# Loading attention's first head, a mask tile and four bias tiles in the last projection block of a float32 transformer layer

## The chip, the cores and the metric

The kernel runs on one core of a Trainium2 chip. The metric is the device time of one execution in microseconds (us). The core's engines work side by side and meet only at semaphores: TensorE (PE, matmuls; PEld is its weight load), VectorE (DVE), ScalarE (ACT), GpSimd (POOL) and SyncE (SP), which here only issues DMAs. SP and ScalarE each have a DMA queue of their own; both use the same 16 DMA engines.

## The reference

Two layers on `x` of 4 sequences x 1024 tokens x 512 channels, all in float32:

```python
# layer 0: low-rank response, gated by a pooled gate
x = x + strength * ((x @ basis) @ basis.T[:, :R] @ resp_w.T + resp_b + safety_bias)
# layer 1
x = _ln(x) * (1.0 + scale) + shift                     # scale, shift from the timestep
q, k, v = x @ Wq + bq, x @ Wk + bk, x @ Wv + bv        # 16 heads of 32
scores = einsum('bhqd,bhkd->bhqk', q / sqrt(32), k) + attention_bias
scores = where(src_mask, -inf, scores)
ctx = softmax(scores) @ v
x = x + (ctx @ Wo + bo)
x = x + (_gelu2((_ln(x) * g2 + beta2) @ W1 + b1) @ W2 + b2)   # 2048 hidden
```

`attention_bias` is a full 4 x 16 x 1024 x 1024 float32 tensor (268 MB), read once.

## The kernel before, in words

Four stages follow each other, each with instruction streams per engine written out by hand and a barrier at its end (`Scope.close`, reached once every engine's stream has ended): `conditioning` (gate, basis, splitting of Wq, Wk, Wv), `projections`, `attention`, `feed_forward`. Results pass between stages through scratch tensors in DRAM. Matmul operands are split in a high and a low part (float32r), and a product is three matmuls.

`projections` goes through eight blocks of 512 tokens (`NBLK`). In a block's `slot`, TensorE makes twelve outputs of twelve 512-column matmuls each: four tiles of q, four of k, four of v (`output`, L689). ScalarE evicts each q and k tile as `out_f` and `out_hi`, VectorE makes `out_lo`, and SP stores both parts twice to `q_scratch` and `k_scratch` (L557, L560), 256 KB per issue; then come four v stores (L566). In the same slot the next block's normalised input `y`, its transposed halves `xm_hi` and `xm_lo`, and the copy `xo` with the output bias are made (none in the last block). ScalarE turns four mask tiles per block from bytes to bf16 and stores them by its own queue (L735). GpSimd converts Wo into two parts after its last front (L618, L620). SP's stream ends with waits for all stores (L584 to L588).

`attention` works on 512 tiles of 128 queries x 1024 keys: 64 heads (batch x head) of 8 tiles (`NQT`), in groups of four heads (32 tiles). Per tile: TensorE makes the score (L1040), GpSimd adds the mask tile to the bias tile (L1022; for row 3 of each head TensorE adds the mask instead, L1044), VectorE joins score and bias and takes the maximum (L1182), ScalarE takes the exponential (L1120), TensorE transposes (L1059), and the matmuls with v of the previous head stand between (L1073). The score of tile j+3 is issued ahead of the transposes of tile j; there are two score banks. SP's order is written by `group`: the bias ring has 16 buffers, and the load of tile j waits until the exponential of tile j-16 is done. `load_head` loads k and q of one head (512 KB each, L947, L948), in one of two buffers. In the first group heads 0 and 1 are loaded at tile 0 of each, the later ones ahead of the bias of tile 6 of that head (`r == NQT - 2`). The eight mask tiles of a batch stay resident; the first batch's are loaded one behind each of head 0's bias tiles, v (in four pieces) behind head 1's.

At attention's end SP loads the context tiles 0 and 1 of the first feed-forward block into `keep["cx"]` (`load_context`, four DMAs per tile, L1235), and then stores the last four heads' contexts. `feed_forward` projects the context with Wo tile by tile (`project`, L1429), adds `xo`, normalises, and goes through W1 and W2. In its front, SP issues b2, the residual block, two pieces of W1, then the context tiles 2 and 3. ScalarE takes `high_cx(0)`, `high_cx(1)`, the high part of the first weight piece (L1535), `high_cx(2)` (L1541), the next piece, `high_cx(3)`; VectorE makes the low parts in the same order (L1596, L1600) and adds the projection to the residual (`attended`, L1607). `project(2)` waits for `attended(0)`.

Of the kernel before, what the change touches and what calls it, by code (L numbers as in the profile page):

```python
# [32 lines left out]
P = 128  # L33
# [16 lines left out]
NPROB = 4  # L50
SCORES_AHEAD = 3
# [71 lines left out]
def conditioning(nc, io, keep, scratch):  # L123

    with ExitStack() as ctx:
# [43 lines left out]
        wraw = k.sb("wraw", [P, 2, D * 2])  # L169
# [227 lines left out]
        def _(dve):  # L397
# [70 lines left out]
            link(dve.tensor_copy(keep["m4"][:, :, :], p_uv[:, :].rearrange("p (c n) -> p c n", c=KC)))  # L468

def projections(nc, io, keep, scratch):

    with ExitStack() as ctx:
        k = Scope(nc, ctx, "a_")
        x, x_in = keep["x"], keep["x_in"]
        wo_raw = k.sb("wo_raw", [P, KC, D])
# [3 lines left out]
        y = k.sb("y", [P, NT, D])  # L481
        xo = k.sb("xo", [P, NT, D])
# [3 lines left out]
        xm_hi = [k.sb(f"xm_hi{i}", [P, KC, TB], F32R) for i in range(2)]  # L486
        xm_lo = [k.sb(f"xm_lo{i}", [P, KC, TB], F32R) for i in range(2)]
        out_f = k.sb("out_f", [P, 2, TB])
# [53 lines left out]
        def _(sp):  # L542
# [35 lines left out]
            sp.dma_start(wo_raw[:, :, :], io["L1_cond_Wo"].rearrange("(c p) n -> p c n", p=P)).then_inc(wo_in, 16)  # L578
# [13 lines left out]
        def _(pool):  # L592
# [24 lines left out]
            pool.wait_ge(wo_in, 16)  # L617
            pool.tensor_copy(keep["wo"][0][:, :, :], wo_raw[:, :, :]).then_inc(wo_hi, 1)  # L618
            pool.wait_ge(wo_hi, 1)
            pool.tensor_tensor(keep["wo"][1][:, :, :], wo_raw[:, :, :], keep["wo"][0][:, :, :].bitcast(F32), ALU.subtract).then_inc(wo_lo, 1)  # L620

        @block.tensor
        def _(pe):
# [10 lines left out]
            def features(n):  # L634
                pe.wait_ge(xt_set, KC * (n + 1))
                at_least(pe, feat_set, n)
                for c in range(KC):
                    last = pe.matmul(p_feat[c * R:(c + 1) * R, :], keep["m4"][:, c, 0:R], xt[:, c, :], start=True, stop=True)
                last.then_inc(part_ps, 1)
# [87 lines left out]
        def _(act):  # L727
# [42 lines left out]
            def slot(m, par, last):  # L770
                for i in range(NOUT):
                    if i < NQK:
# [7 lines left out]
                        act.activation(out_f[:, i % 2, :], p_out[i % 3][:, :], ACT.Identity, bias=bias, scale=(scale, 1.0)[side])  # L780
# [19 lines left out]
        def _(dve):  # L800
# [51 lines left out]
            def slot(m, par, last):  # L852
                for i in range(NOUT):
# [5 lines left out]
                    if i < NQK:  # L859
                        dve.wait_ge(qk_act, NQK * m + i + 1)  # L860
                        r = i % RING
                        dve.tensor_tensor(out_lo[:, r, :], out_f[:, i % 2, :], out_hi[:, r, :].bitcast(F32), ALU.subtract).then_inc(qk_lo, 1)
# [14 lines left out]
def attention(nc, io, keep, scratch):  # L877
# [5 lines left out]
    with ExitStack() as ctx:  # L883
        k = Scope(nc, ctx, "b_")
        q = k.sb("q", [P, 2, S], F32R)
        key = k.sb("key", [P, 2, S], F32R)
        val = k.sb("val", [P, NKC, P])
        bias = k.sb("bias", [P, NBIAS, S])
        mask = k.sb("mask", [P, NQT, S], BF16)
# [854 lines left out]
```

## Time and profile before

| | us |
|---|---|
| median of 3 runs | 2310.36 (2309.72 to 2310.64) |
| the profiled execution | 2310.12 |
| its span (first to last instruction) | 2308.3 |

| engine | busy us in the span | share |
|---|---|---|
| PE (matmul) | 2232.5 | 97% |
| PEld | 1683.0 | 73% |
| DVE | 1574.7 | 68% |
| ACT | 1250.0 | 54% |
| POOL | 1167.0 | 51% |

By the timelines, conditioning and the first front run to about 92 us, projections to 411 us, attention's first load is issued at 415.6 us, its last matmul lies at 1466 us, and feed_forward goes from 1470 us to the end. The DMA moved 538 MB, 233 GB/s on average over the span. Busy shares are averages over stages; an idle stretch is read from a timeline (what stood still, how long, and what ended it).

### The profile page before, as it was taken

What the parts mean: (1) busy time and instruction counts of PE and PEld (TensorE: products, weight loads), DVE (VectorE), ACT (ScalarE), POOL (GpSimd) and SP (SyncE); (2) the same over time, 40 slices, a digit from 0 to 9 for tenths busy, and PEclk for the clock granted to TensorE, in tenths of its full rate; (3) what the DMA queues carried; (4) which work ended last, traced back from release to release, by engine and by line L of the source; (5) the groups of instructions that cost most, each with busy time, mean ns of one, the idle gap of its engine ahead of it and who ended that gap; (6) DMA issues with size and microseconds to landing.
All of it is one profiled execution on the core that took longest, in us unless ns stands there. A gap on an engine that the chain in (4) does not pass through costs nothing. (4 is left out here: it accounts for less than half of the span.)

```text
span 2308.3 us, 45388 instructions
## 1 busy us (share of the span) xinstructions
PE 2232.5 (97%) x14649; PEld 1683.0 (73%) x14713; DVE 1574.7 (68%) x2895; ACT 1250.0 (54%) x2203; POOL 1167.0 (51%) x714
## 2 busy tenths in 40 slices
PE   7799999699999999999999999799999999999999
PEld 1577778477777777777777777578888888888887
DVE  7565655589999999999999999665444434444443
ACT  2244444488898888888988889432121211212121
POOL 5333342699989999899989998110101001010100
PEclk9699999899999999999999999899999999999999
DMA  7499999999999999999999998432111112111110
GB/s 263 161 339 343 346 355 328 366 374 345 349 365 363 340 347 348 375 347 341 343 379 343 351 348 287 120 120 88 51 50 41 59 32 68 64 44 49 39 37 19
DMA packets 242689, 538.38 MB, mean 233 GB/s; under 512 B 29741, under 2 KB 82989, under 8 KB 242618
## 3 DMA queue, kind: packets, MB, share of 16 engines
q1 hardware_dynamic: 231256, 519.83, 62.4%
q10 hardware_dynamic: 11362, 17.67, 2.3%
q8 instruction: 36, 0.59, 0.1%
q14 instruction: 35, 0.29, 0.0%
HBM read 419.94 MB, written 117.47 MB: 233 GB/s over the span
## 5 line engine op out<-in xcount | busy, mean ns | idle before, releaser
L1022 POOL TENSOR_TENSOR b_bias<-b_bias,b_mask 128x1024 f32<-128x1024 f32 x448 | 946.2, 2159 | 108.2 <-DMA b_mask<-mask_scratch 65.6
L1182 DVE CUSTOM_DVE_ANT_0 b_bias<-b_p_s,b_bias 128x1024 f32<-128x1024 f32 x512 | 619.8, 1211 | 30.0 <-POOL b_bias L1022 17.1
L1120 ACT ACTIVATE b_prob<-b_bias,b_negmax 128x1024 f32<-128x1024 f32 x512 | 588.6, 1150 | 89.6 <-DVE b_negmax L1182 79.5
L1059 PEld LDWEIGHTS b_p_t<-k_ident,b_prob 128*128 128x128 f32 x4096 | 476.0, 141 | 180.0 <-issue 106.2
L1059 PE MATMUL b_p_t<-k_ident,b_prob 128*128 128x128 f32 x4096 | 588.5, 277 | 1.1 <-ACT b_probt L1129 0.9
L1579 ACT ACTIVATE f_act_f<-f_p_h,f_b 128x512 f32<-128x512 f32 x128 | 88.0, 688 | 606.4 <-PE f_p_h L1481 606.3
L1191 DVE COPY b_probt<-b_p_t 128x512 f32<-128x512 f32 x512 | 352.4, 688 | 65.0 <-PE b_p_t L1059 63.2
L1040 PE MATMUL b_p_s<-b_key,b_q 128*128 128x512 f32 x1024 | 366.4, 439 | 21.1 <-DMA b_q<-q_scratch 14.9
L1406 POOL TENSOR_TENSOR f_ht_f<-f_y,f_b 128x512 f32<-128x512 f32 x28 | 36.0, 1286 | 622.0 <-DVE f_y L1607 622.0
L1129 ACT ACTIVATE b_probt<-b_p_t 128x512 f32<-128x512 f32 x512 | 297.5, 581 | 9.9 <-PE b_p_t L1059 9.9
L1073 PE MATMUL b_p_pair<-b_probt,b_val 128*32 128x256 f32 x4096 | 274.3, 386 | 1.1 <-DVE b_ctxn L1206 1.1
L1481 PE MATMUL f_p_h<-f_ht_hi,f_w 128*128 128x512 f32 x1008 | 256.8, 397 | 0.6 <-DVE f_act_f L1658 0.6
L1481 PEld LDWEIGHTS f_p_h<-f_ht_hi,f_w 128*128 128x128 f32 x1008 | 188.8, 188 | 46.1 <-DVE f_act_f L1658 1.1
L1496 PE MATMUL f_p_o<-f_w,f_act_lo 128*128 128x512 f32 x512 | 202.7, 396 | 0.0
L1494 PE MATMUL f_p_o<-f_w,f_act_hi 128*128 128x512 f32 x512 | 202.7, 396 | 0.0
L1495 PE MATMUL f_p_o<-f_w,f_act_hi 128*128 128x512 f32 x512 | 202.4, 395 | 0.0
L1658 DVE SCALAR_TENSOR_TENSOR f_act_f<-f_p_h,f_b,f_act_f 128x512 f32<-128x512 f32 x128 | 95.9, 749 | 117.9 <-ACT f_act_f L1579 117.9
L1040 PEld LDWEIGHTS b_p_s<-b_key,b_q 128*128 128x128 f32 x1024 | 156.3, 193 | 23.8 <-DMA b_q<-q_scratch 9.7
L1073 PEld LDWEIGHTS b_p_pair<-b_probt,b_val 128*32 128x32 f32 x4096 | 107.7, 109 | 88.1 <-issue 44.2
L1607 DVE TENSOR_TENSOR f_y<-f_p_f,f_y 128x512 f32<-128x512 f32 x32 | 22.1, 690 | 183.2 <-PE f_p_f L1429 183.2
L1481 PE MATMUL f_p_h<-f_ht_lo,f_w 128*128 128x512 f32 x504 | 138.1, 396 | 0.0
L1665 DVE CAST f_act_hi<-f_act_f 128x512 fp32r<-128x512 f32 x128 | 54.7, 427 | 108.7 <-PE f_p_o L1496 103.8
(225 smaller groups left out, 2677.9 us busy)
## 6 DMA issues: line engine op xcount, KB each, us to landing
b_bias<-in_fside_Bx16xSxS SPq DMA_DIRECT2D x512, 512.0 KB, 5.9
b_key<-k_scratch SPq DMA_DIRECT2D x64, 512.0 KB, 6.1
b_q<-q_scratch SPq DMA_DIRECT2D x64, 512.0 KB, 7.0
q_scratch<-a_out_hi SPq DMA_DIRECT2D x64, 256.0 KB, 2.4
q_scratch<-a_out_lo SPq DMA_DIRECT2D x64, 256.0 KB, 2.4
k_scratch<-a_out_hi SPq DMA_DIRECT2D x64, 256.0 KB, 3.6
k_scratch<-a_out_lo SPq DMA_DIRECT2D x64, 256.0 KB, 4.3
c_xin<-in_x SPq DMA_DIRECT2D x4, 2048.0 KB, 13.1
```

The lines of the kernel that those rows point to most:

```text
L1022: pool.tensor_tensor(bias[:, buf, :], bias[:, buf, :], mask[:, r, :], ALU.add).then_inc(masked, 1)
L1040: last = pe.matmul(p_s[j % 2][:, cols], q[:, h % 2, r * P:(r + 1) * P], key[:, h % 2, cols], start=True, stop=not on_pe)
L1059: last = pe.transpose(bank[:, c * P:(c + 1) * P], prob[:, j % NPROB, kc * P:(kc + 1) * P], keep["ident"][:, :])
L1073: last = pe.matmul(p_ctx[rows, :], val[:, kc, h * HD:(h + 1) * HD], probt[:, h % 2, u, kc, :], start=kc == 0, stop=kc == NKC - 1)
L1120: act.activation(prob[:, j % NPROB, :], bias[:, j % NBIAS, :], ACT.Exp, bias=negmax[:, h % 2, col:col + 1], scale=-1.0, accum_out=total[:, ...
L1129: act.activation(probt[:, h % 2, r // 2, 0:NKC // 2, t * P:(t + 1) * P], p_t[T_BANK[2 * j]][:, :].rearrange("p (c n) -> p c n", n=P), ACT. ...
L1182: dve.tensor_tensor_reduce(bias[:, j % NBIAS, :], p_s[j % 2][:, :], bias[:, j % NBIAS, :], -1.0, NO_KEY, ALU.add, ALU.min, negmax[:, h % 2 ...
L1191: dve.tensor_copy(probt[:, h % 2, r // 2, NKC // 2:NKC, t * P:(t + 1) * P], p_t[T_BANK[2 * j + 1]][:, :].rearrange("p (c n) -> p c n", n=P ...
L1481: last = pe.matmul(p_h[f % 2][:, :], left, right, start=i == 0, stop=i == len(products) - 1)
L1494: pe.matmul(p_o[t][:, :], hi, w2[0][:, f, :], start=f == 0, stop=False)
L1495: pe.matmul(p_o[t][:, :], hi, w2[1][:, f, :], start=False, stop=False)
L1496: last = pe.matmul(p_o[t][:, :], lo, w2[0][:, f, :], start=False, stop=f == FC - 1)
```

## The change

Six edits go together.

1. Shared memory: `q`, `key`, one mask tile and `NEARLY = 4` bias tiles (with their semaphores) are allocated around both projections and attention. Up to the last block the projections use this memory for other things: `y` and `xo` lie in the four bias tiles, `xm_hi` and `xm_lo` of the even blocks in `q` and `key`, one half of `out_f` in a new tile `third`. To make room, Wo's raw tile holds only half of Wo, and `m4` keeps 32 of its 128 columns.
2. Wo comes in halves: the first at the old place, the second at step 3 of the last block's slot on SP, once GpSimd has converted the first.
3. `first_units`, at step 5 of the last block's slot on SP: head 0's q and k, mask tile 0, bias tiles 0 to 3, each behind waits for what used the memory before. It stands ahead of the stores of step 5.
4. `attention` leaves out these loads. Mask tiles 1 to 7 are still loaded at its start.
5. In the first group of attention the loads of heads 2 and 3 stand at tile 4 of the head, not at tile 6.
6. The third context tile is loaded at attention's end into `third`, with a semaphore of its own, and `feed_forward` issues only the fourth.

```diff
@@ projections
-        wo_raw = k.sb("wo_raw", [P, KC, D])
+        wo_raw = k.sb("wo_raw", [P, 2, D])
-        y = k.sb("y", [P, NT, D])
-        xo = k.sb("xo", [P, NT, D])
+        y, xo = (keep["bias"][:, n:n + 2, :].rearrange("p a (b d) -> p (a b) d", b=2) for n in (0, 2))
...
+            def load_wo(half):
+                at_least(sp, wo_lo, half)
+                sp.dma_start(wo_raw[:, :, :], io["L1_cond_Wo"].rearrange("(c p) n -> p c n", p=P)[:, 2 * half:2 * half + 2, :]).then_inc(wo_in, 16)
+
+            def first_units():
+
+                sp.wait_ge(out_ps, NOUT * (NBLK - 1))
+                for r, tile, there, of in ((0, "q", "q_in", "q"), (KC, "key", "key_in", "k")):
+                    sp.wait_ge(qk_out[r], 64 * 2)
+                    sp.dma_start(keep[tile][:, 0, :].bitcast(F32), scratch[of][0].rearrange("s r n -> (s r) n")).then_inc(keep[there][0], 16)
+                sp.wait_ge(mask_out[0], 16)
+                sp.dma_start(keep["mask"][:, :], scratch["mask"][0]).then_inc(keep["mask_in"][0], 16)
+                sp.wait_ge(xmt_ps, KC * NBLK)
+                sp.wait_ge(xo_set, NT * NBLK)
+                sp.wait_ge(xo_out, 16 * NBLK)
+                for r in range(NEARLY):
+                    sp.dma_start(keep["bias"][:, r, :], io["fside_Bx16xSxS_0"].rearrange("b h (t p) k -> (b h) t p k", p=P)[0, r]).then_inc(keep["bias_in"][r], 16)
+
             def slot(m, last):
                 for i in range(NQK):
                     side, g = divmod(i, KC)
                     b, f = m // 2, m % 2
+                    if last and i == 3:
+                        load_wo(1)
+                    if last and i == 5:
+                        first_units()
                     sp.wait_ge(qk_act, NQK * m + i + 1)
...
-            pool.tensor_copy(keep["wo"][0][:, :, :], wo_raw[:, :, :]).then_inc(wo_hi, 1)
...
+            for half in range(2):
+                mine = slice(2 * half, 2 * half + 2)
+                pool.wait_ge(wo_in, 16 * (half + 1))
+                pool.tensor_copy(keep["wo"][0][:, mine, :], wo_raw[:, :, :]).then_inc(wo_hi, 1)
+                pool.wait_ge(wo_hi, half + 1)
+                pool.tensor_tensor(keep["wo"][1][:, mine, :], wo_raw[:, :, :], keep["wo"][0][:, mine, :].bitcast(F32), ALU.subtract).then_inc(wo_lo, 1)
@@ attention, SP's group
-                    if first and h < 2 and r == 0:
+                    if first and h == 1 and r == 0:
                         load_head(g, h)
-                    if r == NQT - 2 and not (first and h < 2):
+                    if r == (NQT - 4 if first else NQT - 2) and not (first and h < 2):
                         load_head(g, h)
                     at_least(sp, prob_set, UG * g + j - NBIAS + 1)
-                    sp.dma_start(bias[:, j % NBIAS, :], bias_u[HG * g + h, r]).then_inc(bias_in[j % NBIAS], 16)
-                    if first and h == 0:
+                    if not first or j >= NEARLY:
+                        sp.dma_start(bias[j % NBIAS], bias_u[HG * g + h, r]).then_inc(bias_in[j % NBIAS], 16)
+                    if first and h == 0 and r:
                         load_mask(b, r)
...
-            for t in range(2):
+            for t in range(3):
                 load_context(sp, scratch, keep, 0, t)
@@ feed_forward, SP
             load_pieces(0, 2)
-            load_cx(0, 2)
             load_cx(0, 3)
@@ feed_forward, ScalarE
             def high_cx(n, t):
                 tile = NT * n + t
-                act.wait_ge(cx_in[t % 2], 16 * HG * (NT // 2 * n + t // 2 + 1))
+                if isinstance(n, int) and n == 0 and t == 2:
+                    act.wait_ge(cx_in[2], 16 * HG)
...
-                act.activation(cx_hi[:, t % 2, :, :], cx[t % 2][:, :, :], ACT.Copy).then_inc(cx_hi_set, 1)
+                act.activation(cx_hi[:, t % 2, :, :], context(n, t), ACT.Copy).then_inc(cx_hi_set, 1)
```

## Rows read from the trace of the kernel before

**Rows 1.** The page's first line: the span.

```profile
span 2308.3 us, 45388 instructions
```

**Rows 2.** Windows, mid-attention: stretch, length, busy us (count) per engine, PEclk, DMA share, GB/s.

```profile
600.00:1400.00 800.00, 796.60 (x7360) 579.48 (x7409) 744.53 (x1302) 717.44 (x1303) 739.99 (x351) 1.00 0.96 352
```

**Rows 3.** Waits, 340 to 480 us: total us, times, longest us.

```profile
PE b_p_s L1040 <- DMA b_q<-q_scratch: 14.9, 2, 9.2
```

**Rows 4.** TensorE's timeline, 416 to 470 us: start, length, instruction, idle before and releaser.

```profile
420.46 2.07 PE L1040 MATMUL b_p_s<-b_key,b_q 128*128 128x512 f32 x4 [9.24 <-DMA b_q<-q_scratch]
...
443.98 0.73 PE L1040 MATMUL b_p_s<-b_key,b_q 128*128 128x512 f32 x2 [1.02 <-DVE b_negmax L1182]
...
455.20 1.03 PE L1059 MATMUL b_p_t<-k_ident,b_prob 128*128 128x128 f32 x8
461.94 1.19 PE L1040 MATMUL b_p_s<-b_key,b_q 128*128 128x512 f32 x2 [5.71 <-DMA b_q<-q_scratch]
...
468.60 0.71 PE L1040 MATMUL b_p_s<-b_key,b_q 128*128 128x512 f32 x2
```

**Rows 5.** GpSimd's timeline, 377 to 480 us.

```profile
377.45 4.63 POOL L620 TENSOR_TENSOR k_wo<-a_wo_raw,k_wo 128x2048 fp32r<-128x2048 f32 x1
422.92 6.29 POOL L1022 TENSOR_TENSOR b_bias<-b_bias,b_mask 128x1024 f32<-128x1024 f32 x3 [40.85 <-DMA b_mask<-mask_scratch]
...
440.38 39.90 POOL L1022 TENSOR_TENSOR b_bias<-b_bias,b_mask 128x1024 f32<-128x1024 f32 x19 [1.30 <-DMA b_bias<-in_fside_Bx16xSxS]
```

**Rows 6.** The timeline of SP's DMA issues, 390 to 447 us.

```profile
390.11 2.06 SPq L557 DMA_DIRECT2D q_scratch<-a_out_hi  x2
...
407.46 4.88 SPq L566 DMA_DIRECT2D v_scratch<-a_v  x4
415.58 0.36 SPq L947 DMA_DIRECT2D b_key<-k_scratch  x1
...
446.11 0.87 SPq L948 DMA_DIRECT2D b_q<-q_scratch  x1
```

**Rows 7.** Tile view: the issue of b_q at 446.1 us, then the four v stores.

```profile
DMA to landing us min/median/max: 15.7/15.7/15.7
...
DMA to landing us min/median/max: 2.3/3.3/3.5
```

**Rows 8.** Windows between 390 and 462 us.

```profile
390.00:395.00 5.00, 5.00 (x23) 4.02 (x22) 1.39 (x2) 2.29 (x4) 0.00 (x0) 1.00 0.85 315
...
400.00:405.00 5.00, 5.00 (x24) 3.99 (x23) 1.55 (x3) 2.68 (x4) 0.00 (x0) 1.00 1.05 393
...
409.00:412.00 3.00, 2.22 (x10) 1.47 (x8) 0.84 (x2) 0.00 (x0) 0.00 (x0) 1.00 0.94 286
412.00:414.30 2.30, 0.00 (x0) 0.00 (x0) 0.00 (x0) 0.00 (x0) 0.00 (x0) 0.82 0.40 117
414.30:417.30 3.00, 0.00 (x0) 0.00 (x0) 0.00 (x0) 1.28 (x1) 0.00 (x0) 0.50 0.23 68
...
440.00:462.00 22.00, 14.25 (x110) 9.59 (x109) 15.37 (x28) 15.27 (x28) 21.62 (x11) 0.98 1.03 406
```

**Rows 9.** TensorE's timeline, 1478 to 1483 us.

```profile
1478.06 0.61 PE L1429 MATMUL f_p_f<-k_wo,f_cx_hi 128*128 128x512 f32 x2
...
1482.15 1.19 PE L1429 MATMUL f_p_f<-k_wo,f_cx_hi 128*128 128x512 f32 x2 [3.26 <-DVE f_y L1607]
```

**Rows 10.** ScalarE's timeline, 1477 to 1481 us.

```profile
1477.59 0.63 ACT L1535 ACTIVATE f_w<-f_o 128x512 fp32r<-128x512 f32 x1 [6.32 <-DMA f_o<-in_L_cond_W]
1480.05 0.63 ACT L1541 ACTIVATE f_cx_hi<-k_cx 128x512 fp32r<-128x512 f32 x1 [1.83 <-DMA k_cx<-ctx_scratch]
```

**Rows 11.** VectorE's timeline, 1480 to 1490 us.

```profile
1480.71 0.69 DVE L1600 TENSOR_TENSOR f_cx_lo<-k_cx,f_cx_hi 128x512 fp32r<-128x512 f32 x1 [1.77 <-ACT f_cx_hi L1541]
...
1489.37 0.69 DVE L1607 TENSOR_TENSOR f_y<-f_p_f,f_y 128x512 f32<-128x512 f32 x1 [0.26 <-PE f_p_f L1429]
```

**Rows 12.** Windows, 1470 to 1475 us.

```profile
1470.00:1475.00 5.00, 3.47 (x8) 2.80 (x9) 1.29 (x2) 1.15 (x2) 0.00 (x0) 0.50 0.63 198
```

More of the change, by code:

```diff
@@ L637, in features @@
                 for c in range(KC):
-                    last = pe.matmul(p_feat[c * R:(c + 1) * R, :], keep["m4"][:, c, 0:R], xt[:, c, :], start=True, stop=True)
+                    last = pe.matmul(p_feat[c * R:(c + 1) * R, :], keep["m4"][:, c, :], xt[:, c, :], start=True, stop=True)
                 last.then_inc(part_ps, 1)
@@ L1021, in group @@
                     pool.wait_ge(bias_in[buf], 16 * (UG // NBIAS * g + j // NBIAS + 1))
-                    pool.tensor_tensor(bias[:, buf, :], bias[:, buf, :], mask[:, r, :], ALU.add).then_inc(masked, 1)
+                    pool.tensor_tensor(bias[buf], bias[buf], mask[r], ALU.add).then_inc(masked, 1)
             with pool.Fori(0, NG) as g:
@@ L1043, in scores @@
                         cols = slice(n * 512, (n + 1) * 512)
-                        last = pe.matmul(p_s[j % 2][:, cols], keep["identb"][:, :], mask[:, r, cols], start=False, stop=True)
+                        last = pe.matmul(p_s[j % 2][:, cols], keep["identb"][:, :], mask[r][:, cols], start=False, stop=True)
                 last.then_inc(qk_ps, 1)
@@ L1269, in feed_forward @@
         t_bank = p_f + p_h
-        yb_first = [ht_f[:, i, :] for i in range(2)] + [act_f[:, i, :] for i in range(2)]
+        yb_first = [ht_f[:, i, :] for i in range(2)] + [act_f[i] for i in range(2)]
         w_in, small_in, b2_in, y_in, yb_out, yb_in, o_out = (
@@ L1707, in build_stages @@
         keep["cx"] = [k.sb(f"cx{i}", [P, KC, P]) for i in range(2)]
[L1708 removed]
+        keep["third"] = k.sb("third", [P, TB])
+        keep["cx_in"] = k.sems("cx_in", 3)
         keep["x_in"] = k.sem("x_in")
[L1710 to L1719 removed]
+        with ExitStack() as middle:
+            m = Scope(nc, middle, "m_")
+            keep["q"] = m.sb("q", [P, 2, S], F32R)
+            keep["key"] = m.sb("key", [P, 2, S], F32R)
+            keep["bias"] = m.sb("bias", [P, NEARLY, S])
+            keep["mask"] = m.sb("mask", [P, S], BF16)
+            keep["bias_in"], keep["mask_in"] = m.sems("bias_in", NBIAS), m.sems("mask_in", NQT)
+            keep["q_in"], keep["key_in"], keep["qkbm"] = m.sems("q_in", 2), m.sems("key_in", 2), m.taken
+            with ExitStack() as early:
+                e = Scope(nc, early, "e_")
+                keep["m4"] = e.sb("m4", [P, KC, R])
+                keep["fold"] = e.sb("fold", [P, P])
+                keep["x"] = e.sb("x", [P, NT, D])
+                keep["rw"] = e.sb("rw", [P, D], F32R)
+                keep["wqkv"] = [tuple(e.sb(f"w{n}{part}", [P, KC, D], F32R) for part in ("hi", "lo")) for n in "qkv"]
+                conditioning(nc, io, keep, scratch)
+                projections(nc, io, keep, scratch)
+            attention(nc, io, keep, scratch)
         feed_forward(nc, io, keep, scratch, out)
```

74 lines of the change are left out of this document (36 added, 38 removed).

## The prediction

> **What bounds the kernel now.** I read the page first: the span is 2308.3 us [rows 1], the run it belongs to took 2310.12 us, so 1.8 us lie outside the span. The page shows TensorE busy nearly everywhere, so a gain can come only from stretches where TensorE stands still or runs at its low clock. A windows view of the middle of attention shows 796.6 us of matmul in 800 us at a granted clock of 1.00 [rows 2]: between about 470 and 1460 us nothing but TensorE counts, and whatever is won ahead of that stretch arrives unshortened at its end. So I went to its two edges, where the change works.
>
> The waits view from 340 to 480 us names the loss at the front edge: TensorE's scores waited 14.9 us in two waits for head loads of q, the longest 9.2 us [rows 3]. TensorE's timeline shows both. The first scores stand at 420.46 us after 9.24 us idle, so the projections end at 411.2 us, and tile 16's score (the first of head 2) at 461.94 us after 5.71 us idle; between 443.98 and 456.2 us TensorE has hardly a gap, and after the second wait its matmul pairs take 1.19 us until about 468 us, where 0.71 us returns [rows 4]. GpSimd adds mask to bias, 2.1 us a tile without a pause once fed: tile 0 at 422.92, tile 8 at 440.38 us [rows 5]. SP's queue shows when the loads are issued: attention's first at 415.58 us, q of head 2 at 446.11 us [rows 6]. That load landed 15.7 us after its issue, whereas the v stores into a queue that is running empty land in as little as 2.3 us [rows 7]. The windows between tell why: from 440 to 462 us the DMA engines are full at 406 GB/s, and in the last projection block they are nearly full too, the only real hole being 412 to 417.3 us around the barrier [rows 8]. So the front edge is bound by bytes, and bytes moved across the barrier are not bytes saved.
>
> **The loads in the last block.** They add two head loads of 0.52 MB, a mask tile of 0.26 MB, four bias tiles of 0.52 MB each and the second half of Wo (0.52 MB): 3.93 MB. SP issues Wo's half at slot step 3 (390.1 us in the trace before) and the other seven at step 5, at about 396.5 us. Their waits cost nothing: GpSimd ends the whole Wo conversion at 382.1 us [rows 5], the xo store stands ahead of the whole block in SP's queue, and the rest belongs to block 6 or earlier. The conversion in halves is the same work for GpSimd, which then does nothing until attention. What is queued behind them on SP are the k and v stores: eight issues at some 0.5 us are 4 us, so the last v store leaves SP near 415 rather than 412 us [rows 6]. That is covered by the queue of bytes, which is longer.
>
> Bytes: taking 393 GB/s as full for these stores (400 to 405 us [rows 8]; the same rows show 315 in 390 to 395 and 286 in 409 to 412), there is 0.39 + 0.32 + about 0.1 = 0.8 MB of room up to 412 us. The backlog there is 3.93 - 0.8 = 3.1 MB, and 0.27 MB follow it as before (117 GB/s over 2.3 us). 3.4 MB at 0.40 MB/us is 8.5 us, so the data end at 420.5 us and the last v store is confirmed at about 421.3 us, not 414.3. The barrier takes 1.3 us as before (SP's last v issue lies at 412.0 and lands at 414.3, the first load goes out at 415.58 us [rows 6, 7]): attention starts at 422.6 us, **7.0 us later**. Both ends: 0 if the stores were not held up by loads issued earlier, 10 us if nothing of the 3.93 MB found room. TensorE's last block is not touched: its evictions wait for the stores of the block before, and ScalarE's mask loads go through their own queue.
>
> At this place a rule speaks against the change. The row shows the order held in one queue: q of head 2 lands 15.7 us after its issue, behind the bias tiles in front [rows 7]. In the Trainium skill's words (page "DMA: Bandwidth & Descriptors", section on queues, rings and completion order) each engine takes the descriptors of a ring in ring order, but switches between rings of different queues by packets. By it SP's stores wait for the bias tiles, and ScalarE's mask tiles do not; the trace agrees on the first. Without it the slip would be the 0 above.
>
> **The start of attention.** Head 0 and tile 0's mask and bias are there, so the scores and GpSimd's tile 0 begin at 422.8 us, against 420.46 and 422.92 us: the first tile gains nothing. Mask 1 is now SP's first load; like the v store it needs 2.3 us or somewhat more, 425.4 us. Then GpSimd: tile 1 to 427.5, tile 2 to 429.6, tiles 4 to 7 to 438.0 us. New data flow from 424.3 us (1.7 us behind the barrier, as 417.3 stands to 415.58 [rows 6, 8]); up to bias 8 they are 5.5 MB, 13.6 us, so 437.9 us. Tile 8 starts at 438.1 instead of 440.38 us, **2.2 us sooner**, and TensorE, which was without gaps behind it, would ask for head 2 at 454.0 instead of 456.2 us.
>
> What is late next is still q of head 2. Ahead of it, after the barrier, stand seven masks, 16 bias tiles (4 to 19, since the load moves from position 22 to 20), heads 1 and 2 and four v pieces: 12.8 MB. Before it were 17.3 MB. The same sum for the kernel before, 417.3 + 17.3/0.402, gives 460.3 against the 461.8 us that the trace has, so I add 1.5 us: 424.3 + 31.9 + 1.5 = 457.7 us. **Score 16 runs 4.2 us sooner**, after a wait of 3.7 us instead of 5.7. Checked by what is conserved: Wo's half costs +1.3, two bias tiles behind instead of ahead -2.6, the room used in 390 to 414 us some -3 us; together -4.3. I take 4.3. Bounds: 0, if the order gives nothing and the room was none, and 9, if the stores were not held up, since then the hole of 412 to 417.3 us is filled as well.
>
> The low clock after the wait: before, TensorE ran low from 461.94 to about 467.6 us [rows 4]. In the last stage it is low after 3.26 us of idleness as well (pairs of 1.19 instead of 0.61 us [rows 9]). A 3.7 us wait lies beyond this, so I give nothing for it; if the clock stayed high the half of 5.7 us, 2.8 us, would come on top. Head 3 (position 28, issued near 455 us) lands 13 us behind head 2, at 471 us, and is needed eight tiles behind it, at least 15 us by GpSimd's seven tiles of 2.1 us: no new wait.
>
> **The third context tile.** At the last stage's start ScalarE waits 1.83 us for this tile and takes it at 1480.05 us, 2.46 us behind the first weight piece at 1477.59 us [rows 10]. VectorE takes it at 1480.71 us and from there runs almost without a gap (0.26 us before 1489.37) to the last tile [rows 11]; TensorE's project(2) stands at 1482.15 us [rows 9]. With the tile there, ScalarE takes it right behind the piece, at 1478.2 us, VectorE at 1478.9 us, and the chain moves **1.8 us** forward. Now late is the weight piece, whose loads are unchanged. Project(1) ends at 1478.5 us and a gap of about 1.7 us before project(2) may leave the clock high, worth up to 1.4 us, which VectorE's chain mostly hides. Bounds 0 and 3. The four extra issues in attention stand ahead of the last four stores at some 0.5 us each, in a queue nearly idle by then.
>
> **Costs at nothing.** The aliased buffers change addresses only. Half of Wo less at 84 us is hidden by the early projections; m4's smaller tile saves a copy of some tenths outside any loop.
>
> **Sum.** 2310.12 - 4.3 - 1.8 = 2304.0 us for the profiled run; the median of the runs is 0.24 us higher, so 2304.2 us.
>
> **Rivals.**
> 1. *The stores are not held up.* If v's completion needs only its own bytes, the barrier stays near 416 us and the bias tiles fill the hole around it. Against it: the 15.7 us landing. Attention gains 9 us, the last stage 1.8: 2299.5 us. The clock staying high after the shorter wait (2301.4 us) belongs to the same side.
> 2. *The front gains nothing.* The room in the last block is none, since the engines' share there is 0.85 to 1.05 [rows 8] and the rate of mixed loads and stores may be a little lower: slip 10 us, q of head 2 at 461 us. Left is the last stage: 2308 us, or 2310 if weights hold it too.
> 3. *Slower.* One mechanism: with loads and stores mixed in one queue the transfer rate falls in 396 to 421 us. The sum's gain of 6.1 us is used up when the 3.93 MB need 16 us instead of 10, at 245 GB/s; at the 198 GB/s of the last stage's first loads [rows 12] they need 20 us, and the time is 2314 us. Against it: loads alone move at 406 and stores alone at 393 GB/s [rows 8], and a mix would have to stay far below both.
>
> **How the numbers follow.** About 0.2% (4.6 us) is what a measurement of this kernel can tell from no change. Forecast 0.48 (of it 0.06 under that bound), rival 1 with the clock 0.22, rival 2 0.22, rival 3 0.08. So faster 0.64, same 0.28, slower 0.08. The range reaches from rival 1's time to rival 2's: 2298.8 to 2308.8 us.
>
> **What would show it.** Attention's first SP load near 422.6 us; GpSimd's tile 0 at about 423 and tile 8 at about 438 us; score 16 near 457.6 us after a wait of 3 to 4 us; up to there a full DMA. Then 800 us of matmul as before, and ScalarE's third context tile directly behind the first weight piece. The forecast is wrong if the barrier stays near 416 us, if tile 16 waits as long as before, or if the evictions of the last block are late.

## The result, and the profile after

The changed kernel takes 2305.7 us (median of 13 runs, 2299.88 to 2309.84), the kernel before 2310.57 us (13 runs, 2306.96 to 2314.56): ratio 0.9977, 95% interval 0.997 to 0.9985. That is 4.9 us less between the medians and 5.3 us less by the ratio, with 3.5 to 6.9 us as the interval. Forecast were 2304.2 us and a gain of 6.1 us. The time agrees, but the parts of the sum do not, as the traces show.

The profiled execution took 2306.8 us. The page's first line, which answers to [rows 1]:

```profile
span 2305.0 us, 45403 instructions
```

The middle of attention, which answers to [rows 2], and the windows at the end of the projections, which answer to [rows 8] (stretch, length, busy us and count per engine, granted clock, DMA share, GB/s):

```profile
390.00:395.00 5.00, 5.00 (x23) 4.04 (x22) 1.26 (x2) 3.81 (x6) 2.12 (x2) 1.00 1.04 379
...
409.00:412.00 3.00, 0.33 (x2) 0.00 (x0) 0.69 (x1) 0.00 (x0) 0.00 (x0) 1.00 1.04 404
412.00:417.00 5.00, 0.00 (x0) 0.00 (x0) 0.00 (x0) 0.00 (x0) 0.00 (x0) 0.67 1.05 405
417.00:420.00 3.00, 0.00 (x0) 0.00 (x0) 0.00 (x0) 0.00 (x0) 0.00 (x0) 0.50 1.12 341
420.00:425.00 5.00, 2.04 (x4) 1.16 (x4) 0.00 (x0) 1.28 (x1) 2.13 (x1) 0.50 0.35 102
425.00:430.00 5.00, 2.44 (x4) 1.18 (x6) 2.96 (x5) 2.48 (x4) 4.21 (x2) 0.50 0.82 295
...
600.00:1400.00 800.00, 796.61 (x7364) 579.60 (x7407) 744.33 (x1303) 717.39 (x1304) 741.50 (x352) 1.00 0.96 352
```

The middle is what it was: 796.61 us of matmul in 800 us. The hole in the DMA's work around the barrier, which lay at 412 to 417 us, is not filled but moved: it now lies at 420 to 424 us. The timeline of SP's issues, which answers to [rows 6], has the eight loads in the last block and the later start of attention:

```profile
387.94 0.59 SPq L552 DMA_DIRECT2D a_wo_raw<-in_L_cond_Wo  x1
...
395.56 0.75 SPq L559 DMA_DIRECT2D m_q<-q_scratch  x1
396.36 1.13 SPq L559 DMA_DIRECT2D m_key<-k_scratch  x1
397.53 0.50 SPq L561 DMA_DIRECT2D m_mask<-mask_scratch  x1
398.14 2.67 SPq L566 DMA_DIRECT2D m_bias<-in_fside_Bx16xSxS  x4
...
410.27 6.44 SPq L587 DMA_DIRECT2D v_scratch<-a_v  x4
422.36 1.30 SPq L992 DMA_DIRECT2D b_more_mask<-mask_scratch  x3
...
444.17 1.34 SPq L973 DMA_DIRECT2D m_q<-q_scratch  x1
```

The four v stores, from the tile view, answer to [rows 7]; before they landed after 2.3 to 3.5 us:

```profile
DMA to landing us min/median/max: 5.4/7.7/8.4
```

TensorE's timeline and GpSimd's, which answer to [rows 4] and [rows 5]:

```profile
422.55 2.04 PE L1066 MATMUL b_p_s<-m_key,m_q 128*128 128x512 f32 x4 [13.22 <-PEq L121]
...
443.61 0.73 PE L1066 MATMUL b_p_s<-m_key,m_q 128*128 128x512 f32 x2 [0.99 <-DVE b_negmax L1208]
...
459.45 1.19 PE L1066 MATMUL b_p_s<-m_key,m_q 128*128 128x512 f32 x2 [3.58 <-DMA m_q<-q_scratch]
...
465.81 0.71 PE L1066 MATMUL b_p_s<-m_key,m_q 128*128 128x512 f32 x2
```

```profile
422.70 2.13 POOL L1048 TENSOR_TENSOR m_bias<-m_bias,m_mask 128x1024 f32<-128x1024 f32 x1 [26.38 <-POOLq L121]
...
440.01 2.14 POOL L1048 TENSOR_TENSOR b_more_bias<-b_more_bias,m_mask 128x1024 f32<-128x1024 f32 x1 [1.26 <-DMA b_more_bias<-in_fside_Bx16xSxS]
```

The clock times look like a success: score 16 runs at 459.45 instead of 461.94 us. But the first score starts after 13.22 us of idleness, so the projections ended at 409.3 us here, and at 411.2 us before [rows 4]. From the end of the projections to score 16 it is 50.1 us, against 50.7 us before: 0.6 us, not the 4.3 us of the forecast. The other 1.9 us come from ahead of attention: the first output of the projections stands at 88.46 us here and at 91.78 us before, and of these 3.3 us the projections lost 1.4 again on their way. The last stage, in TensorE's timeline (the last values of attention, the projections that answer to [rows 9], the first W1 matmul, the first of the steady chain) and then in ScalarE's, which answers to [rows 10]:

```profile
1459.41 3.66 PE L1099 MATMUL b_p_pair<-b_probt,b_val 128*32 128x256 f32 x64 [1.08 <-DVE b_ctxn L1232]
...
1477.81 0.70 PE L1462 MATMUL f_p_f<-k_wo,f_cx_hi 128*128 128x512 f32 x2 [1.86 <-DVE f_y L1645]
...
1490.56 0.79 PE L1492 MATMUL f_p_h<-f_ht_hi,f_w 128*128 128x512 f32 x1 [0.29 <-ACT f_ht_hi L1603]
...
1495.42 0.56 PE L1493 MATMUL f_p_h<-f_ht_hi,f_w 128*128 128x512 f32 x1
1495.81 0.40 PE L1492 MATMUL f_p_h<-f_ht_hi,f_w 128*128 128x512 f32 x1
...
1499.41 0.97 PE L1514 MATMUL f_p_h<-f_ht_hi,f_w 128*128 128x512 f32 x3 [0.63 <-DVE k_third L1696]
```

```profile
1475.11 0.63 ACT L1568 ACTIVATE f_w<-f_o 128x512 fp32r<-128x512 f32 x1 [6.63 <-DMA f_o<-in_L_cond_W]
1475.65 0.61 ACT L1579 ACTIVATE f_cx_hi<-k_third 128x512 fp32r<-128x512 f32 x1
```

The third context tile is taken directly behind the weight piece, as foreseen.

Because the clock times carry what happened earlier, everything below is told by three distances within one execution: from the end of the projections to score 16; from score 16 to attention's last values; and from these to the steady chain of W1 (its first matmul behind the slow ones at the start of the stage, at 1502.83 us before and 1499.41 us after). From there to the end it is 805.5 us before and 805.6 us after. Before they are 50.7, 1000.3 and 40.6 us; after 50.1, 1000.0 and 40.0 us.

### The profile page after: what moved, and what is told of

It reads as the page before. It is cut to its first block and busy times, and to the rows that moved or that the text cites. A ratio compares the mean times of both kernels' runs of the same rounds, so it can differ in the third digit from the quotient of the medians.

```text
span 2305.0 us, 45403 instructions
## 1 busy us (share of the span) xinstructions
PE 2226.8 (97%) x14649; PEld 1683.4 (73%) x14713; DVE 1575.8 (68%) x2895; ACT 1250.3 (54%) x2203; POOL 1167.2 (51%) x716
## 5 line engine op out<-in xcount | busy, mean ns | idle before, releaser
L1048 POOL TENSOR_TENSOR b_more_bias<-b_more_bias,b_more_mask 128x1024 f32<-128x1024 f32 x320 | 680.4, 2173 | 53.3 <-DMA b_more_bias<-in_fside_Bx16xSxS 41.5
L1146 ACT ACTIVATE b_prob<-b_more_bias,b_negmax 128x1024 f32<-128x1024 f32 x384 | 441.2, 1149 | 56.8 <-DVE b_negmax L1208 47.9
L1208 DVE CUSTOM_DVE_ANT_0 b_more_bias<-b_p_s,b_more_bias 128x1024 f32<-128x1024 f32 x384 | 464.2, 1209 | 4.6 <-POOL b_more_bias L1048 2.1
L1066 PE MATMUL b_p_s<-m_key,m_q 128*128 128x512 f32 x1024 | 366.5, 439 | 20.7 <-PEq L121 13.2
L1617 ACT ACTIVATE k_third<-f_p_h,f_b 128x512 f32<-128x512 f32 x64 | 44.1, 688 | 345.7 <-PE f_p_h L1514 344.9
L1617 ACT ACTIVATE f_act_f<-f_p_h,f_b 128x512 f32<-128x512 f32 x64 | 44.0, 688 | 261.8 <-PE f_p_h L1514 261.8
L1066 PEld LDWEIGHTS b_p_s<-m_key,m_q 128*128 128x128 f32 x1024 | 156.4, 193 | 23.2 <-issue 17.4
L1208 DVE CUSTOM_DVE_ANT_0 m_bias<-b_p_s,m_bias 128x1024 f32<-128x1024 f32 x128 | 155.9, 1218 | 24.5 <-POOL m_bias L1048 17.0
L1146 ACT ACTIVATE b_prob<-m_bias,b_negmax 128x1024 f32<-128x1024 f32 x128 | 147.3, 1151 | 26.4 <-DVE b_negmax L1208 25.1
```

Source lines behind the costliest of these rows:

```text
L1048: pool.tensor_tensor(bias[buf], bias[buf], mask[r], ALU.add).then_inc(masked, 1)
L1066: last = pe.matmul(p_s[j % 2][:, cols], q[:, h % 2, r * P:(r + 1) * P], key[:, h % 2, cols], start=True, stop=not on_pe)
L1146: act.activation(prob[:, j % NPROB, :], bias[j % NBIAS], ACT.Exp, bias=negmax[:, h % 2, col:col + 1], scale=-1.0, accum_out=total[:, h % 2 ...
L1208: dve.tensor_tensor_reduce(bias[j % NBIAS], p_s[j % 2][:, :], bias[j % NBIAS], -1.0, NO_KEY, ALU.add, ALU.min, negmax[:, h % 2, col:col + ...
```

## The experiments

They ask four things: what of the gain was chance, which of the two halves of the change carries it, what the loads in the last block cost, and what the place of the later head loads gives. All comparisons are against runs of the kernel before on the same chip (its medians 2309.9 to 2310.1 us).

**e1_after_again**: the changed kernel, unedited, again.

> The changed kernel itself, beside the others on one chip. In its first trace the projections' matmuls ended 1.9 us earlier than before (409.3 against 411.2 us), although the change adds work only in the last block. Theory 'chance': the low clock in the projections' front falls differently in each execution; this trace will then show another end of the projections, while the distances behind it repeat: attention's first load 13 us behind the last projection matmul, score 16 at 37 us behind that load. Rival 'front': the change itself makes the front faster, and the end lies near 409.3 us again.

Measured: 2304.75 us (11 runs), ratio 0.9978 (0.9969 to 0.9986). The first output of the projections stood at 91.43 us and they ended at 411.64 us, as before (91.78 and 411.2); in the first profile of the changed kernel it had been 88.46 and 409.3 us. So the earlier end was chance, a difference between executions: the kernel before, with one line of attention edited (e10 below), showed 89.51 us. The distance to score 16 was 50.2 us, the same as in the first profile. TensorE's timeline has the wait, and behind it something that the first profile did not have:

```profile
461.87 0.70 PE L1066 MATMUL b_p_s<-m_key,m_q 128*128 128x512 f32 x2 [2.80 <-DMA m_q<-q_scratch]
```

**e2_context_only** and **e3_ahead_only**: the two halves of the change, each alone.

```diff
# e2: before, with the context half of the change
-            for t in range(2):
+            for t in range(3):
# (load_context(0, 2) goes to keep["third"], high_cx(2) and low_cx(2) read it;
#  load_cx(0, 2) in the last stage's front is gone)
# e3: after, with that half undone
-            for t in range(3):
+            for t in range(2):
```

> The kernel before with the third context tile fetched ahead and nothing else. The prediction's term was 1.8 us; in the trace of the changed kernel the last stage's chain moved 1.2 us up to the first W1 matmul, of which 0.6 us were lost until the steady part because more of these matmuls ran at the low clock. Theory 'term holds': 1.8 us faster than before. Rival 'clock takes it': 0.3 to 0.8 us faster. Projections and attention as before.

> The changed kernel without the third context tile: only the loads in the last block and the earlier heads 2 and 3. Theory 'bytes': q of head 2 lands 4.3 us sooner by the prediction, 2.5 us by the trace of the changed kernel: 2.5 to 4.3 us faster than before. Rival 'moved only': the stores held up by the loads give it all back, and the time is that of before within 1 us.

Measured: e2 2309.58 us (11 runs), ratio 0.9996 (0.9987 to 1.0005); e3 2307.71 us (12 runs), 0.999 (0.9981 to 0.9998). Alone the context tile gives 0.4 us in the medians, unclear, and 1.0 us in the trace (last values to steady chain 39.7 instead of 40.6 us). The other half alone gives 2.3 us in the medians, 0.5 to 4.4 us by its interval. In e3's trace the projections' end stands 50.1 us ahead of score 16, the wait was 3.25 us with pairs of 0.70 us, and the distance to the last values again 997.4 us.

**e5_heads_at_6**: the changed kernel, only the loads of heads 2 and 3 back at tile 6.

```diff
-                    if r == (NQT - 4 if first else NQT - 2) and not (first and h < 2):
+                    if r == (NQT - 2) and not (first and h < 2):
```

> The changed kernel with the loads of heads 2 and 3 back at tile 6 of the head. Theory 'bytes in order': two bias tiles of 0.52 MB stand ahead of head 2 again, so it lands 2.6 us later behind attention's first load (39 to 40 us instead of 36.5 to 37.1 us), and TensorE's wait before score 16 is 5.5 to 6.5 us; 2.5 us slower than the changed kernel, up to 5 where the clock drops in addition. Rival 'compute sets it' (the wait ends by what the loads wait for, not by bytes): no change against the changed kernel.

Measured: 2309.25 us (10 runs), ratio 0.9997 (0.9987 to 1.0006): the gain is gone, 4.5 us against e1. TensorE's timeline:

```profile
462.54 1.19 PE L1066 MATMUL b_p_s<-m_key,m_q 128*128 128x512 f32 x2 [4.88 <-DMA m_q<-q_scratch]
```

The end of the projections lay at 410.5 us, so score 16 stands 52.1 us behind it: 1.3 us *later* than before. With the loads ahead alone, the front edge loses. The wait for q was nevertheless shorter than before, 4.88 against 5.71 us: TensorE came to it 47.2 us behind the projections' end, and 45.0 us before. A shorter wait is not an earlier score.

**e9_before_heads_at_4** and **e10_before_heads_at_2**: the kernel before, with nothing but this place changed.

```diff
-                    if r == NQT - 2 and not (first and h < 2):
+                    if r == (NQT - 4 if first else NQT - 2) and not (first and h < 2):   # e9
+                    if r == (NQT - 6 if first else NQT - 2) and not (first and h < 2):   # e10
```

> The kernel before with one edit: heads 2 and 3 of the first group loaded at tile 4 of the head instead of tile 6. Theory 'the place is what counts' (the loads in the last block gave nothing without it: 2309.3 against 2310.1 us): head 2 lands 2.6 us sooner behind attention's first load (43.8 instead of 46.4 us), TensorE's wait before score 16 falls from 5.7 to about 3 us, with or without the drop of the clock: 2.6 to 5.4 us faster than before. Rival 'both are needed': under 1 us faster.

> The kernel before with heads 2 and 3 of the first group loaded at tile 2. Theory 'the place is what counts': head 2 lands 5.2 us sooner, the wait before score 16 is 0.5 us or less and the clock stays high: 5.2 to 8 us faster than before, more than the whole change under study. Rival 'the bias tiles are next': GpSimd then waits for bias 18, 19, and the time is no better than with tile 4.

Measured: e9 2306.79 us (10 runs), ratio 0.9983 (0.9973 to 0.9992); e10 2302.68 us (8 runs), 0.9967 (0.9956 to 0.9978). So one edited line of the kernel before gives 3.1 us at tile 4, no less than the 2.3 us of e3, which has the loads in the last block besides, and 7.2 us at tile 2, by the medians more than the whole change (the intervals, 5.1 to 10.2 and 3.5 to 6.9 us, overlap). Score 16 stands 48.6 and 45.7 us behind the projections instead of 50.7: 2.1 us for two bias tiles moved from ahead of head 2 to behind it and 5.0 us for four, where 0.52 MB at 406 GB/s is 1.3 us a tile. TensorE's timeline of e9, then of e10:

```profile
461.70 0.70 PE L1040 MATMUL b_p_s<-b_key,b_q 128*128 128x512 f32 x2 [3.43 <-DMA b_q<-q_scratch]
...
465.06 1.20 PE L1040 MATMUL b_p_s<-b_key,b_q 128*128 128x512 f32 x2
```

```profile
456.81 0.70 PE L1040 MATMUL b_p_s<-b_key,b_q 128*128 128x512 f32 x2 [0.23 <-issue]
```

In e9 the clock fell just behind the wait (the next score's pair takes 1.20 us), and from score 16 to the last values it is 999.0 us. At tile 2 TensorE no longer waits for q at all, and the distance is 997.4 us. e10's rival, that the bias tiles behind would then come late, has fallen with its 4.1 us over e9. The hole around the barrier is as large in e10 as before (71 GB/s in 412 to 417 us), so it was not what head 2 needed.

**e11_bias_ahead** and **e12_head_ahead**: the changed kernel with only a part of the loads in the last block; the rest goes back to attention. Both keep Wo's second half there.

```diff
# e11: q, k and the mask tile of head 0 loaded in attention
-                for r, tile, there, of in ((0, "q", "q_in", "q"), (KC, "key", "key_in", "k")):
...
-                sp.dma_start(keep["mask"][:, :], scratch["mask"][0]).then_inc(keep["mask_in"][0], 16)
# e12: the four bias tiles loaded in attention
-                for r in range(NEARLY):
-                    sp.dma_start(keep["bias"][:, r, :], io["fside_Bx16xSxS_0"].rearrange("b h (t p) k -> (b h) t p k", p=P)[0, r]).then_inc(keep["bias_in"][r], 16)
```

> The changed kernel with only the four bias tiles (and Wo's half) in the last block; head 0 and mask tile 0 are loaded at attention's start. The distance from the last projection matmul to attention's first load was 4.4 us before and 13.0 to 13.9 us with all loads. Theory 'slow kinds' (q, k and mask, read back from scratch, move at about 300 GB/s among the stores): the slip is the 4.6 us of the prediction's arithmetic, (2.62 - 0.8)/0.4, so the distance is about 9 us. Rival 'all alike': every byte costs the 8.9 us per 3.93 MB that were measured, with the same room: slip 5.2 us or more, distance 9.6 us or more.

> The changed kernel with only q, k and mask of head 0 (and Wo's half) in the last block; the bias tiles are loaded at attention's start. Theory 'slow kinds': slip 4.4 us, distance 8.8 us. Rival 'all alike': slip 2.6 to 3.4 us, distance 7 to 7.8 us.

Measured, one execution each: e11 2303.91 us, e12 2303.22 us. What they were made for is how far attention's first load slips behind the end of the projections (4.36 us before):

| in the last block | MB | at 0.40 MB/us | measured slip |
|---|---|---|---|
| e12: q, k, mask, Wo half | 1.83 | 4.6 us | 4.0 us |
| e11: four bias tiles, Wo half | 2.62 | 6.5 us | 6.6 us |
| all (first profile, e1, e3, e5) | 3.93 | 9.8 us | 8.7 to 9.4 us |

Both kinds of load pay nearly their full price in bytes. e11's 6.6 us rule out the 4.6 us of the theory that only the loads from scratch are dear; e12's 4.0 us lie between the two expectations, nearer to the theory's 4.4 than to the rival's 2.6 to 3.4 us. Per MB e12 slips by 2.2 us and e11 by 2.5, so the loads from scratch are not the dearer kind. As single executions their times say only that less in the last block is no worse.

**e4_loads_behind_stores**: the seven loads of head 0, mask and bias not at slot step 5 but behind the last v store.

```diff
-                    if last and i == 5:
-                        first_units()
...
                 if not last:
                     store_xo(m + 1)
+                else:
+                    first_units()
```

> The changed kernel with the seven loads of the last block issued behind its last v store instead of ahead of the k stores of step 5. Theory 'held stores' (the barrier waits for stores that stand behind the loads, and the DMA engines are idle around the barrier): the first load of attention goes out near 416.5 us instead of 422.4, the hole around the barrier is filled, the scores start near 417 us, q of head 2 lands near 455 us, and the time is some 3 to 5 us below the changed kernel. Rival 'early is better' (what counts is that the loads have landed when attention starts): tile 0 starts later relative to the barrier and the time is not below the changed kernel's.

Measured: 2301.95 us (5 runs), ratio 0.996 (0.9947 to 0.9972), 2.8 us less than e1. The v stores land in 2.6 to 3.6 us again, attention's first load goes out at 417.50 us (a slip of 2.0 us, where the expected 416.5 us would have been about 1), and the loads run beneath the barrier. The windows of e4:

```profile
409.00:412.00 3.00, 2.10 (x10) 1.34 (x8) 0.72 (x2) 0.00 (x0) 0.00 (x0) 1.00 0.98 304
412.00:417.00 5.00, 0.00 (x0) 0.00 (x0) 0.00 (x0) 0.00 (x0) 0.00 (x0) 0.87 0.91 299
417.00:420.00 3.00, 2.04 (x4) 1.16 (x4) 0.00 (x0) 1.28 (x1) 0.20 (x1) 0.50 0.99 393
420.00:425.00 5.00, 1.22 (x2) 0.50 (x2) 1.23 (x2) 1.24 (x2) 2.57 (x2) 0.50 1.04 408
```

```profile
456.35 0.93 PE L1066 MATMUL b_p_s<-m_key,m_q 128*128 128x512 f32 x2 [3.08 <-DMA m_q<-q_scratch]
```

299 GB/s now run from 412 to 417 us, where 77 GB/s ran before: the hole is filled, and score 16 stands 45.3 us behind the projections (50.2 us in e1). The pair of 0.93 us is one matmul at each clock; the low one lasted to about 460 us and took back 1.6 of the 2.8 us (999.0 us to the last values).

**e6_behind_wo_early**: e4, with both halves of Wo loaded and converted in the early blocks.

```diff
-                    if last and i == 3:
-                        load_wo(1)
...
+            load_wo(1)          # SP, behind slot(0)
...
+            convert(0)          # GpSimd, behind front(1); convert(1) behind the last front
```

> The seven loads behind the last v store, and Wo's second half loaded behind block 0 (GpSimd converts the first half after its second front). Theory 'bytes': 0.52 MB less in the last block, where the engines are full only up to the k stores; with the loads behind the stores the room there is free anyway, so the end of the q load of head 2 is that of the kernel with the loads behind the stores, within 0.7 us. Rival 'every byte counts': 1.3 us sooner. Either way no loss in blocks 1 and 2 from 3.4 us more work of GpSimd there.

Measured: 2301.96 us (5 runs), ratio 0.9965 (0.9948 to 0.9981): no difference to e4. Score 16 stands 45.4 us behind the projections, against 45.3 us in e4, not the 1.3 us sooner of the rival. So at step 3 of the last block, where the DMA share of the kernel before was 0.85 [rows 8], half a megabyte costs nothing that can be seen, as long as the seven loads stand behind the stores.

**e7_behind_wo_heads_at_2** and **e8_heads_at_2_head0_between_v**: e6 with the later head loads at tile 2; then also q, k and the mask of head 0 between the second and third v store.

```diff
# e7
-                    if r == (NQT - 4 if first else NQT - 2) and not (first and h < 2):
+                    if r == (NQT - 6 if first else NQT - 2) and not (first and h < 2):
# e8, in SP's loop over the v stores
+                    if last and t == 2:
+                        first_head()
```

> As the one before, with heads 2 and 3 loaded at tile 2 of the head in the first group. Theory 'bytes in order': head 2 lands 1.3 us sooner per bias tile of 0.52 MB taken from ahead of it, 2.6 us in all against tile 4; the wait before score 16 shrinks from 3.1 to about 0.5 us, the clock stays high, and the time is 2.5 to 5 us below the changed kernel's with loads behind the stores. Rival 'the bias tiles are next': GpSimd waits for bias 18 and 19 that now stand behind, the stall moves to scores 18 to 20, and less than 1 us is won.

> As the one before, with q, k and mask of the first head issued between v stores 1 and 2, where the stores of v (one in 2.8 us) leave the engines room, and only the bias tiles behind the last v store. Theory 'bytes': the barrier stays within 1 us, the room of 409 to 412 us is used, tile 0 starts 1.5 to 2 us sooner and q of head 2 lands about 1 us sooner. Rival 'held stores': 1.3 MB ahead of v stores 2 and 3 delay the barrier by 2 us or more and nothing is won.

Measured: e7 2297.55 us (4 runs), ratio 0.994 (0.9923 to 0.9957); e8 2296.11 us (4 runs), 0.9933 (0.9917 to 0.995). e7's step is 4.4 us against e6; the rival that GpSimd's bias tiles would come late and hold TensorE has fallen, since from tile 8 on GpSimd's longest wait for one up to 470 us is 0.65 us. e8's further 1.4 us lie within the two intervals. Its barrier did not stay within 1 us, as was expected: attention's first load slips by 3.7 us, against 2.0 us in e7. Its score 16, 42.1 us behind the projections (42.6 in e7), waits for VectorE and no longer for a load:

```profile
451.40 0.70 PE L1073 MATMUL b_p_s<-m_key,m_q 128*128 128x512 f32 x2 [0.88 <-DVE b_negmax L1215]
```

e8 is 14 us faster than the kernel before and some 9 us faster than the change. It beats both.

## Why the prediction was right or wrong

The time came out right, but that is in part luck: the loads in the last block brought nothing, and a clock term that was put at zero stood in for them.

**The bytes of the last block: mechanism right, size off.** The stores were held up behind the loads: the v stores landed after 5.4 to 8.4 us, not 2.3 to 3.5, and attention's first load slipped. This is the rule of the Trainium skill (page "DMA: Bandwidth & Descriptors", section on queues, rings and completion order) that a ring's descriptors are taken in its order, and here the trace agrees. But the slip is 8.7 to 9.4 us, not 7.0. The step that failed is the "0.8 MB of room": I read room from GB/s, as what 315 and 286 fall short of 393. The share column of the same rows says otherwise: 0.85 and 0.94 leave 0.15 x 5 us and 0.06 x 3 us of the engines' time, 0.33 MB at these rows' own rates (315/0.85 and 286/0.94 GB/s), or 0.44 MB against the share of 1.04 that the full rows show. e1's windows, in an execution whose projections ended within 0.5 us of before, give the account:

```profile
390.00:395.00 5.00, 5.00 (x23) 4.04 (x22) 1.39 (x2) 2.70 (x4) 0.00 (x0) 1.00 1.02 346
395.00:400.00 5.00, 5.00 (x23) 4.03 (x22) 2.35 (x1) 3.22 (x5) 3.45 (x2) 1.00 1.04 382
400.00:405.00 5.00, 5.00 (x23) 4.00 (x22) 1.99 (x3) 2.47 (x4) 0.00 (x0) 1.00 0.89 289
405.00:409.00 4.00, 4.00 (x19) 3.23 (x18) 0.82 (x2) 1.06 (x1) 0.00 (x0) 1.00 1.04 416
409.00:412.00 3.00, 2.63 (x12) 1.79 (x10) 0.89 (x2) 0.00 (x0) 0.00 (x0) 1.00 1.02 409
412.00:417.00 5.00, 0.00 (x0) 0.00 (x0) 0.36 (x1) 0.00 (x0) 0.00 (x0) 0.92 1.05 406
417.00:420.00 3.00, 0.00 (x0) 0.00 (x0) 0.00 (x0) 0.00 (x0) 0.00 (x0) 0.50 1.05 398
420.00:425.00 5.00, 0.00 (x0) 0.00 (x0) 0.00 (x0) 0.00 (x0) 0.00 (x0) 0.50 0.66 199
```

Rate times length, summed to 412 us, is 7.98 MB. The kernel before moved 7.83 MB in that time; the windows that the sums need and [rows 8] does not have are these:

```profile
395.00:400.00 5.00, 5.00 (x23) 4.04 (x22) 1.13 (x2) 3.95 (x6) 0.00 (x0) 1.00 1.04 376
...
405.00:409.00 4.00, 4.00 (x19) 3.22 (x18) 1.23 (x2) 0.00 (x0) 0.00 (x0) 1.00 1.02 388
...
412.00:417.00 5.00, 0.00 (x0) 0.00 (x0) 0.00 (x0) 1.28 (x1) 0.00 (x0) 0.65 0.27 77
```

So 0.15 MB of the 3.93 MB found room up to 412 us. Over the whole stretch e1 moves 12.2 MB to 425 us and the kernel before 8.2 MB to 417 us: 4.0 MB more, the added loads and nothing else.

**From the first load to score 16: 35.0 us forecast, 36.5 to 37.1 measured.** Besides the order of the loads, a dip in the rate is missing from my sum. In the first 7.64 us behind the first load the kernel before moves at 318 GB/s (2.43 MB), the changed one at 252 (1.93 MB), e1 at 270 (2.06 MB), e3 at 255. That is 0.4 to 0.5 MB, or 0.9 to 1.2 us. The windows of one microsecond in the changed kernel's first profile:

```profile
424.00:425.00 1.00, 0.59 (x2) 0.00 (x0) 0.00 (x0) 0.00 (x0) 0.82 (x1) 0.50 1.04 391
425.00:426.00 1.00, 0.00 (x0) 0.00 (x0) 1.00 (x1) 0.00 (x0) 0.88 (x1) 0.50 0.87 281
426.00:427.00 1.00, 0.71 (x2) 0.50 (x2) 0.23 (x2) 0.73 (x1) 1.00 (x1) 0.50 0.44 117
427.00:428.00 1.00, 0.51 (x2) 0.00 (x0) 0.58 (x1) 0.51 (x2) 1.00 (x2) 0.50 0.74 272
428.00:429.00 1.00, 0.29 (x1) 0.29 (x2) 0.66 (x2) 0.31 (x1) 1.00 (x1) 0.50 1.04 401
```

The engines are not full here (0.44), although SP had issued three mask loads and several bias loads by then. Three half-size mask loads lead where a head and a mask led before; e11 and e12, edits of the changed kernel, bear on it. There q and k, or two bias tiles, go out first, and the same 7.64 us move 303 and 308 GB/s; in e5, led by three masks, it is 266. So the dip goes with what leads the queue. Why masks in front cost rate is open.

**GpSimd's tile 8: wrong, by the longer slip and the dip.** It was to come at 438.1 us, 2.2 us sooner. It ran at 440.01 us, which is 30.7 us behind the projections' end (31.6 us in e1) against 29.2 us before.

**The wait of 3.7 us: right in number, wrong in cause.** The first profile has 3.58 us. The forecast let q come 4.2 us sooner and TensorE ask for it 2.2 us sooner. Measured from the projections' end, q came 0.6 us sooner (0.5 in e1), and TensorE asked 1.5 us later, at 46.5 instead of 45.0 us (47.4 in e1; 45.7 in e2 and 45.2 in e9, whose fronts are that of before), as GpSimd's tile 8 was late by about as much. So most of the shorter wait is time that TensorE had already lost ahead of it.

**The 4.3 us.** The check "by what is conserved" had three terms: Wo's half +1.3, two bias tiles behind head 2 -2.6, room -3. The experiments measure them one by one. The place of the heads is -2.1 (e9 against before) or -1.8 us (e1 against e5): the forecast was right in kind and 0.5 to 0.8 us too large. The other two together should be -1.7 and are +1.3 us (e5 against before; +0.9 against e2): the room term is nearly zero and the dip comes on top. What is left to score 16 is a gain of 0.5 to 1.1 us. So rival 2 described the loads correctly, the front gaining nothing from them, and e5 shows it.

**The clock: the step that repaid the error.** I gave nothing for a clock that stays high, and named 2.8 us if it did. It did stay high in e1 and e3, and the distance from score 16 to the last values is 997.4 us there against 1000.3 us before: 2.8 us. In the first profile it fell (3.58 us of waiting, pairs of 1.19 us), and there the gain up to the last values is 0.9 us and the rest the chance of the front. Where the clock holds, most of the 3.2 to 3.8 us missing from the 4.3 were thus replaced by a term that I had put at zero. That the sum fits is luck to this extent.

**The third context tile: 1.8 us forecast, about 1.3 measured.** ScalarE takes it at 1475.65 us, 0.54 us behind the weight piece: right. VectorE's chain follows; the first W1 matmul stands 31.2 us behind the last values, against 32.4 us before (e1: 30.6 us), so 1.2 to 1.8 us are won up to there. But the first W1 matmuls then run longer at the low clock, 0.63 us each up to 1495.4 us in the fence above (8.9 us from the first of them to the steady chain, 8.2 before), and the steady chain begins only 0.6 (first profile), 1.0 (e2) or 1.4 us (e1) sooner. e3 without the tile needed 42.3 us where the kernel before needs 40.6 us, so the pair e1 and e3 gives 3.0 us. Of e3's 1.6 us, 0.9 are a later weight piece (16.3 us behind the last values instead of 15.4) and 0.6 a longer stretch from the first W1 matmul to the steady chain (8.9 us instead of 8.2); why they came is open. All traces together are steadier than any pair: the ten executions with the tile need 38.6 to 40.0 us from the last values to the steady chain, 39.4 on average, and before, e9 and e10 without it 40.6 to 40.7. The timed pair of before and e2 puts the term between a loss of 1.2 and a gain of 3.0 us.

**The sum again, with what was measured.** For e1, against the profile before: 0.5 to score 16, 2.8 by the clock, 1.4 in the last stage, less 0.4 for projections that ended later, makes 4.3 us, which is the difference between the starts of the steady chains (1502.83 and 1498.57 us). e1's medians give 5.3 us, with 3.2 to 7.2 us as the interval.

**The rivals.** Rival 1, stores not held up, fell, save for its companion, the high clock. Rival 3, a lower rate for a mix of loads and stores, fell: both profiles moved 404 to 416 GB/s between 405 and 417 us. The nearest to it, with full engines, is 337 GB/s at a share of 1.03 from 400 to 405 us in e3, where 393 ran before, far from the 245 that it needed; e1's 289 in that window stands at a share of 0.89. The bounds of the range, 2298.8 and 2308.8 us, are 0.7 and 0.8 us wider than the rivals' times that they are said to be, 2299.5 and 2308.

## What to carry to other kernels

Read the room in a DMA stretch from the engines' share, not from its GB/s. A load that is issued ahead of a barrier pays only where the engines would otherwise stand still; issued ahead of the stores that the barrier waits for, it delayed the barrier here by nearly its own bytes (8.7 to 9.4 us for 3.93 MB), and issued behind the last of them it filled the hole beneath it (e4). Where the first wait behind a barrier is for bytes, look first at what stands in the queue ahead of the transfer that is late: one line of order gave 7.2 us (e10), by the medians more than the whole change. And compare waits only together with the time at which they begin, since a wait also shrinks when the waiting engine is late.

## What the runs showed of the hardware

- A transfer rate is not a degree of filling: at a share of 1.02 to 1.05 the DMA engines moved 346, 376, 382, 393, 406 and 416 GB/s in different windows of the last block and the hole behind it. The Trainium skill (page "DMA: Bandwidth & Descriptors", section "Where 436 GB/s comes from") puts the ceiling of the ports at 435 GB/s; the highest window of three microseconds or more read here is 419.
- TensorE's clock after a wait for q: it stayed at 2.4 GHz in the runs with 2.30 (e11), 2.80 (e1) and 3.25 us (e3), fell to 1.2 GHz at the first matmuls behind the wait after 3.08 (e4), 3.12 (e12), 3.42 (e6) and 3.43 us (e9), and stood at 1.2 GHz after 3.58 (first profile), 4.88 (e5), 5.45 (e2) and 5.71 us (before). The order is not strict. From score 16 to the last values it is 997.4 us in the first group, 999.0 in the second and 999.2 to 1000.3 in the third, so a wait that shrinks from five to three microseconds can bring up to 2.8 us more than its own length.
- The end of the first front differs by 3.5 us between executions (first output at 88.46 to 91.93 us), in both kernels alike, and the end of the projections lies between 409.0 and 413.1 us. A gain of 5 us can't be read from the clock times of two single profiles; it can be from distances within each.
